# The end of a layer in a four-layer graph network on one core: who applies the norm, in what order three groups go through their steps, and when the next hop's products run

## The edit

- Build: the second half of `rest` (VectorE) comes after unit 1 instead of unit 0, and the second `low_attrs` (ScalarE) after window 2 instead of window 0.
- Layer one's end: ScalarE writes the normed rows, as (value x inverse + shift), where VectorE subtracted the mean and multiplied. VectorE computes the inverse and the shift. Its loop takes the features of group b-2, the moments of group b and the scales of group b-1 in one turn; ScalarE runs three relus ahead.
- Hop 11: the products of each arriving group of features for the first three output groups run as it comes.
- Hop 10: output group 1's products with the first 20 feature tiles run ahead of the wait for the last feature group.

```diff
@@ -324,6 +324,22 @@
         def unit_of(mi):
 
             return mi // (NG * T), mi // T % NG, mi % T
+
+        def inv2(b):
+
+            return small[:, 32 + 4 * (b % 2):36 + 4 * (b % 2)]
+
+        def shift2(b):
+
+            return small[:, 40 + 4 * (b % 2):44 + 4 * (b % 2)]
+
+        def mv2(b):
+
+            return small[:, 24:32].rearrange("p (n e) -> p n e", e=2) if b % 2 else mv[:, 0:4, :]
+
+        def dev2(b):
+
+            return small[:, 48 + 4 * (b % 2):52 + 4 * (b % 2)]
 
         def pairs_of(t0):
 
@@ -403,6 +419,8 @@
         s_bn = sem("s_bn")
         s_row1 = sem("s_row1")
         s_relu = sem("s_relu")
+        s_rs = sem("s_rs")
+        s_ap = sem("s_ap")
         s_y = sem("s_y")
         s_x3 = sem("s_x3")
         s_asad = sem("s_asad")
@@ -688,7 +706,7 @@
             def build_group(i, par, more):
                 for w in range(WG):
                     evict(i, par, w)
-                    if w == 0:
+                    if w == 2:
                         low_attrs(i, par, 1)
                     if more and w == 9:
                         low_attrs(i, par + 1, 0)
@@ -762,11 +780,35 @@
             act.wait_ge(s_bnv, 1)
             act.activation(bnv[:, 2:3], bnv[:, 1:2], ACT.Sqrt, bias=eps_c[0:D, :]).then_inc(s_bnsd, 1)
             act.wait_ge(s_bn, 1)
-            for b, (t0, n) in enumerate(BL):
+
+            def relu(b):
+
+                t0, n = BL[b]
                 act.activation(eaT[0:D, t0 * P:(t0 + n) * P], eaT[0:D, t0 * P:(t0 + n) * P], ACT.Relu, bias=bnv[:, 5:6], scale=bnv[:, 4:5]).then_inc(s_relu, 1)
-                if b >= 1:
-                    root(NB + b - 1, BL[b - 1][1])
-            root(2 * NB - 1, BL[-1][1])
+
+            def root2(b):
+
+                n = BL[b][1]
+                act.wait_ge(s_var, NB + b + 1)
+                act.activation(dev2(b)[:, 0:n], mv2(b)[:, 0:n, 1], ACT.Sqrt, bias=eps_c[:]).then_inc(s_sd, 1)
+
+            def applied(b):
+
+                t0, n = BL[b]
+                act.wait_ge(s_rs, b + 1)
+                for j in range(n):
+                    last = act.activation(xs[:, t0 + j, :], V[:, b % 2, j, :], ACT.Identity, bias=shift2(b)[:, j:j + 1], scale=inv2(b)[:, j:j + 1])
+                last.then_inc(s_ap, 1)
+
+            for b in range(3):
+                relu(b)
+            root2(0)
+            for b in range(NB):
+                if b + 3 < NB:
+                    relu(b + 3)
+                if b + 1 < NB:
+                    root2(b + 1)
+                applied(b)
             for b in range(NB):
                 low(11, b)
 
@@ -947,7 +989,7 @@
                 v.wait_ge(s_pl, i * 4 + (2 * par + 2))
                 for u in range(NU):
                     build_unit(i, par, u)
-                    if u == 0:
+                    if u == 1:
                         rest(i, par, 1)
                     elif more and u == 3:
                         rest(i, par + 1, 0)
@@ -1220,16 +1262,46 @@
             c.add(v.tensor_tensor(bnv[:, 6:7], bnv[:, 0:1], bnv[:, 4:5], ALU.mult))
             c.here()
             v.tensor_tensor(bnv[:, 5:6], vecs[:, 2:3], bnv[:, 6:7], ALU.subtract).then_inc(s_bn, 1)
-            for b, (t0, n) in enumerate(BL):
-                xb = xs[:, t0:t0 + n, :]
+
+            def l1_moments(b):
+
+                t0, n = BL[b]
                 v.wait_ge(s_y, b + 1)
-                v.wait_ge(s_gh, 10 * NB + NB + b - 1 + (b == 0))
-                v.tensor_tensor(V[:, b % 2, 0:n, :], bank[:, b, 0:n * D].rearrange("p (t d) -> p t d", d=D), xb, ALU.add).then_inc(s_free, 1)
+                v.tensor_tensor(V[:, b % 2, 0:n, :], bank[:, b, 0:n * D].rearrange("p (t d) -> p t d", d=D), xs[:, t0:t0 + n, :], ALU.add).then_inc(s_free, 1)
                 v.wait_ge(s_free, NB + 10 * NB + b + 1)
-                c.add(norm(NB + b, V[:, b % 2, 0:n, :], n, xb))
+                for j in range(n):
+                    c.add(v.bn_stats(small[:, 6 * j:6 * j + 6], V[:, b % 2, j, :]))
                 c.here()
-                c.add(v.tensor_tensor(V[:, b % 2, 0:n, :], xb, cols(9, t0, n), ALU.mult))
-                split(V[:, b % 2, 0:n, :], 1, t0, n)
+                for j in range(n):
+                    last = v.bn_aggr(mv2(b)[:, j, :], small[:, 6 * j:6 * j + 6])
+                    if j < n - 1:
+                        c.add(last)
+                last.then_inc(s_var, 1)
+
+            def l1_scales(b):
+
+                n = BL[b][1]
+                v.wait_ge(s_var, NB + b + 1)
+                v.wait_ge(s_sd, NB + b + 1)
+                c.add(v.reciprocal(inv2(b)[:, 0:n], dev2(b)[:, 0:n]))
+                c.here()
+                v.scalar_tensor_tensor(shift2(b)[:, 0:n], mv2(b)[:, 0:n, 0], -1.0, inv2(b)[:, 0:n], ALU.mult, ALU.mult).then_inc(s_rs, 1)
+
+            def l1_features(b):
+
+                t0, n = BL[b]
+                v.wait_ge(s_ap, b + 1)
+                v.wait_ge(s_gh, 11 * NB + b - 1 + (b == 0))
+                c.add(v.tensor_tensor(S[:, b % 2, 0:n, :], xs[:, t0:t0 + n, :], cols(9, t0, n), ALU.mult))
+                split(S[:, b % 2, 0:n, :], 1, t0, n)
+
+            for b in range(NB + 2):
+                if b >= 2:
+                    l1_features(b - 2)
+                if b < NB:
+                    l1_moments(b)
+                if 1 <= b <= NB:
+                    l1_scales(b - 1)
 
             general_hop(11)
             for b, (t0, n) in enumerate(BL):
@@ -1630,6 +1702,28 @@
                         for b in range(NB):
                             after(b)
 
+            FIRST = 3
+
+            def products(b, par, a_, z_):
+
+                t0, n = BL[b]
+                for jj in range(n):
+                    for t in range(a_, z_):
+                        last = pe.matmul(bank[:, b, jj * 2 * D:(jj + 1) * 2 * D], C[:, t, (t0 + jj) * P:(t0 + jj + 1) * P], GH[:, par, t, :],
+                                         start=t == 0 and jj == 0, stop=jj == n - 1 and t == T - 1)
+                return last
+
+            def arriving(kk, par):
+
+                at = [0] * FIRST
+                for g in range(NB):
+                    pe.wait_ge(s_gh, kk * NB + g + 1)
+                    for b in range(min(g + 1, FIRST)):
+                        if g < NB - 1:
+                            pe.wait_ge(s_free, kk * NB + b + 1)
+                            products(b, par, at[b], BL[g][0] + BL[g][1])
+                            at[b] = BL[g][0] + BL[g][1]
+
             def dense_hop(kk, par, after):
                 for b, (t0, n) in enumerate(BL):
                     pe.wait_ge(s_free, kk * NB + (b + 1))
@@ -1642,12 +1736,26 @@
                                                      start=t == 0 and jj == 0, stop=jj == n - 1 and t == T - 1)
                         last.then_inc(s_agg, 1)
                         continue
+                    if kk == 11 and b < FIRST:
+                        if b == 0:
+                            arriving(kk, par)
+                        last = products(b, par, BL[NB - 1][0], T)
+                        last.then_inc(s_agg, 1)
+                        continue
+                    if kk == 10 and b == 1:
+                        last = products(b, par, T - 5, T)
+                        last.then_inc(s_agg, 1)
+                        after(b)
+                        continue
                     early = T - 5 if b == 0 else T
                     if b == 0:
                         pe.wait_ge(s_gh, kk * NB + (NB - 2))
                     for lo_, hi_ in ((0, early), (early, T)):
                         if lo_ == hi_:
                             continue
+                        if lo_ and kk == 10:
+                            pe.wait_ge(s_free, kk * NB + 2)
+                            products(1, par, 0, T - 5)
                         if lo_:
                             pe.wait_ge(s_gh, kk * NB + NB)
                         for jj in range(n):
```

## What the kernel has to compute

```python
x = _layernorm(x + _L0_gnn_ref(x, src, dst))          # ten hops: h = 0.9 * (A h, degree-normed) + 0.1 * h0
x = _layernorm(x + _L1_gnn_ref(x, edge_index, edge_attr_32, ...))
x = _layernorm(x + _L2_gnn_ref(x, ...))               # two hops, then two 64x64 linear maps
x = _layernorm(x + _L3_gnn_ref(x, edge_index, ...))   # attention over edges, four heads

# layer one
msg = x[src] + (edge_attr @ We + be)
out = segment_sum(msg, dst) + x
h = out @ W1 + b1
h = relu((h - mean(h, 0)) * rsqrt(var(h, 0) + 1e-5) * gamma + beta)
return h @ W2 + b2
```

## Baseline

| what | value |
| --- | --- |
| time before, median of 3 runs | 1313.79 us (1310.27 to 1314.24) |
| the profiled execution's own time | 1312.94 us |
| its span in the profile | 1311.0 us |
| TensorE busy | 1171.5 us (89%) |
| VectorE busy | 884.3 us (67%) |
| ScalarE busy | 624.2 us (48%) |
| in the build, 160 to 260 us: TensorE, VectorE, ScalarE busy | 85.40, 96.56, 67.20 us of 100 |
| from 720 to 760 us: TensorE, VectorE, ScalarE busy | 28.49, 27.61, 6.43 us of 40 |

### Profiler output for the unedited kernel

The page is one execution under the profiler, slowest core; times in us unless marked ns, Lnnn a source line. Parts: engine busy times, 40 slices in busy tenths (PEclk is TensorE's granted clock), DMA queues, the critical chain, the costliest instruction groups (busy, mean ns, idle before and its releaser), DMA issues.

```text
span 1311.0 us, 41073 instructions
## 1 busy us (share of the span) xinstructions
PE 1171.5 (89%) x17195; PEld 1106.4 (84%) x17195; DVE 884.3 (67%) x2404; ACT 624.2 (48%) x1143; POOL 63.0 (5%) x113
## 2 busy tenths in 40 slices
PE   0688888888999999999998699499999999999996
PEld 0588888888999999999986699488888888887996
DVE  1899999996443443443732723679778878887887
ACT  0566666662000000000112101478788888888886
POOL 2000000001111111111000001000000000000000
PEclk9855555558999999999999699699999999999998
DMA  1544444430000000000000000000000000000000
GB/s 27 83 70 60 63 65 68 63 58 11 3 3 2 3 2 2 3 2 2 3 2 2 1 2 2 1 2 1 2 1 2 2 1 2 2 2 1 7 12 12
DMA packets 133692, 21.47 MB, mean 16 GB/s; under 512 B 132961, under 2 KB 133378, under 8 KB 133538
## 3 DMA queue, kind: packets, MB, share of 16 engines
q1 hardware_dynamic: 132190, 18.75, 9.6%
q10 hardware_dynamic: 1252, 0.31, 0.1%
q0 software_dynamic: 96, 0.16, 0.1%
HBM read 18.41 MB, written 0.80 MB: 15 GB/s over the span
## 4 chain that ended last, share of the span: by engine, by line
PE 66%; DVE 17%; ACT 9%; issue 5%; DMA 1%; SPq 1%; POOL 0%; ACTq 0%; DVEq 0%; POOLq 0%
PE bank L1655 34%; PE bank L1781 11%; PE bank L1566 7%; PE bank L1777 5%; ACT Mr L852 4%; DVE Mr L1427 3%; PE bank L1569 3%; DVE ohk L941 2%; DVE ohp L943 2%; DVE Mr L1434 1%; ACT eahl L675 1%; PE bank L1570 1%; PE bank L1772 1%; ACT F L815 1%; DVE F L1326 1%
## 5 line engine op out<-in xcount | busy, mean ns | idle before, releaser
L1655 PEld LDWEIGHTS bank<-GH,C 128*128 128x128 f16 x8025 | 451.6, 98 | 8.3 <-issue 5.1
L1655 PE MATMUL bank<-GH,C 128*128 128x128 f16 x8025 | 453.7, 220 | 4.3 <-DVE GH L995 4.3
L1781 PE MATMUL bank<-F,Mr 128*128 128x260 f16 (+1 forms) x2520 | 343.7, 268 | 7.6 <-DVE Mr L1427 4.0
L852 ACT ACTIVATE Mr<-eaT 128x640 f16<-128x640 f32 x433 | 326.6, 822 | 30.1 <-PE bank L1781 28.1
L1781 PEld LDWEIGHTS bank<-F,Mr 128*128 128x128 f16 x2520 | 218.8, 98 | 31.1 <-DVE Mr L1427 4.7
L1427 DVE TENSOR_TENSOR Mr<-Mr,C 128x640 f16<-128x640 f16 x433 | 195.7, 488 | 72.7 <-ACT Mr L852 71.0
L725 ACT ACTIVATE plo<-bank 128x256 f32<-128x256 f32 (+1 forms) x91 | 32.8, 360 | 400.2 <-PE bank L1655 389.9
L1777 PE MATMUL bank<-FN,C 128*128 128x130 f16 x2260 | 209.8, 220 | 0.9 <-DVE r L1335 0.9
L1100 DVE TENSOR_TENSOR S<-bank,plo 128x256 f32<-128x256 f32 (+1 forms) x91 | 36.0, 395 | 246.9 <-ACT plo L725 246.9
L1566 PE MATMUL bank<-ohk,ohp 128*128 128x100 f16 (+3 forms) x1452 | 168.7, 281 | 10.8 <-DVE ohp L943 10.3
L1777 PEld LDWEIGHTS bank<-FN,C 128*128 128x128 f16 x2260 | 164.1, 98 | 10.5 <-DVE r L1335 1.4
(11 more groups left out here) (229 smaller groups left out, 834.7 us busy)
## 6 DMA issues: line engine op xcount, KB each, us to landing
raw<-in_edges_dram SPq DMA_DIRECT2D x242, 68.0 KB, 2.1
xs<-in_x_dram SPq DMA_DIRECT2D x1, 800.0 KB, 4.5
out_dram<-xs SPq DMA_DIRECT2D x4, 160.0 KB
wg<-in_L_gnn_W_dram ACTq DMA_DIRECT2D x2, 64.0 KB
z<-in_L_gnn_att_src_dram SPq DMA_DIRECT2D x1, 128.0 KB, 2.9
z<-in_L_gnn_att_dst_dram SPq DMA_DIRECT2D x1, 128.0 KB, 3.9
out_dram<-xs SPq DMA_DIRECT2D x1, 128.0 KB
wts<-in_L_gnn_W_dram ACTq DMA_DIRECT2D x3, 16.0 KB
```

The costliest lines, as they stand in the source:

```text
L852: act.activation(Mr[:, mi % RB, :], nadS, ACT.Sigmoid, bias=steep[:, h, t:t + 1], scale=-STEEP / XS).then_inc(s_step, 1)
L1655: last = pe.matmul(bank[:, b, jj * 2 * D:(jj + 1) * 2 * D], C[:, t, (t0 + jj) * P:(t0 + jj + 1) * P], GH[:, par, t, :], start=t == 0 and j ...
L1781: return pe.matmul(bank[:, k, a_:z_], Mr[:, mi % RB, j * P:(j + 1) * P], F[:, t, a_:z_], start=start, stop=t == T - 1)
```

## Measured

New time over old: 0.9847, so faster.

| | before | changed |
| --- | --- | --- |
| median | 1313.76 us (1310.27 to 1314.24, 4 runs) | 1292.9 us (1292.45 to 1293.18, 4 runs) |
| ratio | | 0.9847, 95% interval 0.9829 to 0.9864 |
| span in the profile | 1311.0 us | 1291.0 us |

The account below looks back on a forecast made before the run. VectorE was taken to limit the build and set the pace at layer one's end, with TensorE's waits in hops 10 and 11; 1313.8 - 18.5 (build 7.5, hop 11 8, hop 10 3) = 1295 us, range 1289 to 1304.

Parts of the forecast that it names:

- The build: Build: VectorE's 8.0 us wait over 19 groups for ScalarE's copy of the attributes goes; -7.5 us.
- The rival: Build: ScalarE, held at the low half, starves the three-bank ring, 1 us more in 22 groups; 1325 us; slower 0.05.
- Layer one's end: Layer one's end: ScalarE applies the norm; 3.9 us a group against 4.27, VectorE itself gaining only 2 to 3 us.
- ScalarE's four steps: Layer one's end: VectorE waits in each group for four ScalarE steps, some 0.9 us.
- VectorE's chain: Layer one's end: the chain sets the pace, estimated at 3.9 us a group against 4.27 before.
- the other half of the argument: Layer one's end: the rest comes from TensorE, kept busy by arrived groups' products (288 of 625) until the last group.
- Hop 11: Hop 11: starts about 8 us earlier and no longer stops for the last group; -8 us.
- Hop 10: Hop 10: block one's 80 early products fill TensorE's 2.59 us idle, a short wait for block 0's sum added; -3 us.

## Looking back

### Why the prediction was right

**The main cause.** Two waits went, and they account for most of the 20.9 us. In the build VectorE, the engine with the most to do there, waited in 20 of 22 groups for ScalarE's copy of the attributes; with one step of VectorE's put behind its next unit of work (and nothing else) a group took 11.4 us in place of 11.8 to 12.0, and the run 1304.1 us in place of 1313.6. At layer one's end TensorE waited for the features of a whole layer; now it multiplies the groups that have come, and the stretch from layer one's batch norm to the end of hop 11 took 55.3 us in place of 61.8, 6.5 us less. With the products of arriving groups taken out again, 1292.9 us became 1302.1: that is more than 6.5, because the new order of layer one's end, which stayed, costs 2.5 us by itself. Hop 10 brought most of the rest, 3.8 us by the profiles.

**The build: right in kind, too small.** Forecast were 7.5 us; the move alone brought 9.5 us by the medians, and in the two profiles 10.55 were gained at the build's end. The term was the listed idle time, 8.0 us in 19 pieces from 60 to 310 us. A twentieth piece of 0.47 us lies ahead of that stretch. And the profile's wait is the gap after the last operation's end, while VectorE otherwise starts an operation some 0.09 us before the last one ends: in the group looked at, the step from one start to the next fell by 0.46 us where the listed wait was 0.36. Twenty waits of 8.5 us in all, priced in this way, come to about 10.3. The group's period, 11.8 to 12.0 us against VectorE's own 11.39, could be read in the same timeline and gives that sum at once: about 0.5 us in each of 21 groups, and from the first to the last second half of `rest` 249.35 us before and 239.14 now.

Why there was a wait is to be seen in the one group, but for the build's first, of the kernel before that had none. VectorE's second halves of `rest` in the timeline of before:

```profile
244.69 0.82 DVE L931 TENSOR_TENSOR raw<-raw,eahl 128x640 f32<-128x640 f32 x1 [0.46 <-ACT eahl L675]
...
256.07 0.82 DVE L931 TENSOR_TENSOR raw<-raw,eahl 128x640 f32<-128x640 f32 x1
...
268.00 0.82 DVE L931 TENSOR_TENSOR raw<-raw,eahl 128x640 f32<-128x640 f32 x1 [0.44 <-ACT eahl L675]
```

TensorE's one-hot products of three windows late in that group, from the same timeline:

```profile
251.39 0.71 PE L1566 MATMUL bank<-ohk,ohp 128*128 128x150 f16 x6
...
252.28 0.46 PE L1566 MATMUL bank<-ohk,ohp 128*128 128x150 f16 x6
...
252.92 0.46 PE L1566 MATMUL bank<-ohk,ohp 128*128 128x150 f16 x6
```

From 244.69 to 256.07 it took 11.38 us, all that the change later gave to every group. The products of a window had fallen from 0.71 to 0.46 us and came 0.64 us apart instead of 0.89: the granted clock was 0.50 from 249 to 251 us and 0.91 on the mean of 252.2 to 256.1. A group of before that has the wait ends like this:

```profile
218.66 0.47 ACT L686 ACTIVATE C<-bank 128x325 f32 x1 [0.53 <-PE bank L1570]
...
220.11 0.75 ACT L675 ACTIVATE eahl<-raw 128x640 f16<-128x640 f32 x1
...
220.88 0.83 DVE L931 TENSOR_TENSOR raw<-raw,eahl 128x640 f32<-128x640 f32 x1 [0.49 <-ACT eahl L675]
```

So the rows read as a ring: TensorE waited for VectorE's one-hots (24.4 us in 20 waits from 60 to 310 us, about one a group), ScalarE's evictions waited for TensorE's windows, which ran at the lower clock, ScalarE's copy came behind them, and VectorE waited for the copy. The change puts a unit of VectorE's own work in between, about 2.2 us against a wait of 0.5, and TensorE's clock no longer set a group's time: with the step moved alone the granted clock of the build was 0.55, as before (0.53), and the gain was whole.

**The rival: did not come.** The forecast named ScalarE, held at the low half, starving TensorE's ring of three banks. With the low half left where it was, ScalarE was held 21.3 us in all, about 1 us a group, and the run took 1304.1 us, as with both moves. TensorE's late windows were still ahead of VectorE's next demand for them.

**Layer one's end: the gain right in kind, a step wrong.** The forecast gave ScalarE's four steps 0.9 us and VectorE's chain 3.9 us a group, a gain of 2 to 3 us. They took 1.43 us, VectorE waited 1.50 for them, and a group took 4.36 us, 0.09 more than the 4.27 of before. The Trainium skill has the size: the page "ScalarE: Activation LUTs", section "What ACT_TABLE_LOAD costs", gives an ACTIVATE 186 ns and 0.833 ns an element, 93 ns more for each per-partition operand, and an overlap of 93 ns back to back. An estimate by that page is 425 ns for one of these (64 elements, a scale and a bias by partition) and 1.42 us for four; the trace agrees, with 423 to 441 ns and 1.43 us.

It did no harm, because the other half of the argument was right: TensorE's own start counts, and once it has arrived groups to work on, it isn't done with them when the last group comes. With the norm put back on VectorE and all else kept the run took 1293.0 us, level with the changed kernel. What brings the last product of layer one forward, from 22.4 to 17.2 us after the batch norm's shift (the step that releases the relus), is mostly the relus run further ahead: with the old norm it came after 18.2 us. That alone brings no time: without the arriving products TensorE idled 8.99 us behind it.

**Hop 11: 6.5 us for 8.** TensorE began it 17.67 us after the batch norm's shift, 7.0 us sooner than before (24.70), not 8. And its slow start was longer: the first 300 products took 19.46 us, which is 2.6 us over 300 times 56.2 ns (26.30 us for 468 before), where before the first 80 lost 1.8 us in the same way; the granted clock was 0.50 in the first 4 us of it and 0.83 in the next 4. The wait for the last group, 0.17 us, is gone.

**Hop 10: 3.8 us for 3.** The idle 2.59 us were filled, and the 20 products behind them took 1.28 us, so that the slow start of the 120 products that came next before (8.28 us, 1.5 us over 120 times 56.2 ns) went too; 0.28 us of new wait came in. Hop 10 was not changed alone in any run, but the profiles of six kernels settle it: from layer zero's last features to the batch norm's shift they took 53.5 to 53.7 us in the three with hop 10 as before and 49.7 us in the three with it changed.

**Left out: hop 0.** In the two profiles 1.05 us of the build's gain was lost by the end of layer zero, all of it in the first products of hop 0. The forecast had no term for it and needed none: two other kernels with the same build and the same layer zero lost less than 0.3 us there (last section).

By the two profiles, then, the build brought 9.5 us at the end of layer zero where 7.5 were forecast, hop 10 brought 3.8 for 3, and hop 11 6.5 for 8: 19.8 for 18.5. That the sum stood so close to the 20.0 of the profiles and the 20.9 of the medians is in part luck, for the errors pulled both ways.

### What to carry to other kernels

Price a wait on the engine that limits a stretch by the period of the loop around it, with and without the wait, rather than by the listed idle time. A consumer moved behind one more unit of its own engine's work can take a whole ring of engines off the path, and here one such move was worth more (9.5 us) than the whole reordered end of a layer (6.5 us). Where TensorE must wait for the last of several groups, let it work on several outputs with the groups that are there: then a producer's chain need not be made faster, and moving its work to another engine may bring nothing, as here. A difference of about 1 us behind a pause, seen in one pair of profiles, is to be looked up in a third before it is explained.

### What the hardware showed that was not expected

The same 100 products behind the same pause took from 7.19 to 8.37 us in six profiles, of which three have the same instructions up to there. TensorE's first 100 products of hop 0 took 8.37 us in the changed kernel and 7.32 before, with the same waits ahead. The timeline of before:

```profile
306.70 7.32 PE L1641 MATMUL bank<-GH,C 128*128 128x128 f16 x100 [3.18 <-DVE GH L995]
```

That of the changed kernel:

```profile
296.16 8.37 PE L1735 MATMUL bank<-GH,C 128*128 128x128 f16 x100 [3.19 <-DVE GH L1037]
```

Like stretches of each, the pause and the four microseconds after it (us, busy time of the engines, granted clock, DMA share and GB/s), first of before:

```profile
305.20:309.00 3.80, 2.30 (x23) 2.33 (x23) 3.56 (x11) 0.00 (x0) 0.00 (x0) 0.50 0.15 28
309.00:313.00 4.00, 4.00 (x65) 4.00 (x64) 3.73 (x15) 0.00 (x0) 0.00 (x0) 0.87 0.00 0
```

And of the changed kernel:

```profile
294.60:298.40 3.80, 2.24 (x22) 2.27 (x23) 3.60 (x11) 0.00 (x0) 0.00 (x0) 0.54 0.07 22
298.40:302.40 4.00, 4.00 (x46) 4.00 (x44) 3.69 (x16) 0.00 (x0) 0.00 (x0) 0.59 0.00 0
```

The granted clock, which has the levels 1.2 and 2.4 GHz (0.50 and 1.00), was 0.87 on the mean of the second stretch before and is 0.59 now. It rose later, after a first stretch in which TensorE was busy about as long, 2.30 and 2.24 us. From these two alone one would say that a gain ahead of a pause comes out 1 us smaller behind it. The other profiles do not bear that out (starts and times in us; the clock is the mean of the like four microseconds):

| kernel | build over | first 100 products | granted clock | layer zero's last features |
| --- | --- | --- | --- | --- |
| before | 301.61 | 7.32 | 0.87 | 665.17 |
| before, both moves in the build | 292.34 | 8.09 | 0.67 | 656.66 |
| before, `rest` moved alone | 292.97 | 7.28 | 0.88 | 656.48 |
| changed | 291.06 | 8.37 | 0.59 | 655.67 |
| changed, norm back on VectorE | 291.87 | 7.55 | 0.81 | 655.64 |
| changed, without arriving products | 292.39 | 7.19 | 0.90 | 655.91 |

The last three have the same instructions up to the end of layer zero, and still the clock rose early in one, late in another. Of the three, the one whose build ended earliest had the latest rise, and layer zero ended within 0.3 us of the same time in all. What makes the clock rise earlier or later in one execution than in another, these runs do not show.
